# A decoder kernel: the first batch of the third attention prepared in the last memory step, and the memory drain placed among its first ten score slots

### Which function is being tuned?

```python
# second layer, each after a layer norm, added to the residual x
# memory (8 heads of 128): one gradient step per chunk, reads, then
vals = _rmsnorm(vals) * (mh_gamma + 1.0) * gate
x = x + shift(vals.reshape(b, n, h * dh) @ w_combine)
# third attention (16 heads of 16): queries from x, keys and values from the context
qp, kp, vp = (ln(x) @ Wq.T + bq, ctx @ Wk.T + bk, ctx @ Wv.T + bv)
scores = einsum('bhqd,bhkd->bhqk', qp, kp) / sqrt(16)
x = x + softmax(scores) @ vp @ Wo.T + bo
```

### What does the change do?

The first batch (G3 = 16 in the kernel's count) is normalised, transposed, projected and split within heads 0 to 6 of the last memory step; its keys and queries are stacked by SyncE from there. The root of the layer norm is computed for batches 0 to 5 in that step and for 6 and 7 in slots 0 to 2. The third attention starts at slot -10 rather than -26, and the memory drain is spread over slots -10 to -1. The transposed values move from the arena to `psums`; the drain's transposes use banks 2 and 3 in turn, its projection bank 5; the rows of ones are filled in three parts. The rest of the diff moves functions outward and renames them.

```diff
-        valsT = arena[:, 4096:6144].rearrange("p (h s) -> p h s", h=MH)
+        valsT = psums
+        DRAIN = -10
+        G3 = 2 * B
-            return range(-26, H * STREAM[first] + 24)
+            return range(DRAIN if first else -26, H * STREAM[first] + 24)
...
         def attention_dve(dve, first):
-            if first:
-                norm_dve(dve, NORM[first])
...
+                if first:
+                    if s in (DRAIN, DRAIN + 1):
+                        scale_values(dve, B - 1, 1, s - DRAIN)
+                    if s in (DRAIN + 1, DRAIN + 2):
+                        for u in range(2):
+                            scale_pair(dve, B - 1, 1, 2 * (s - DRAIN - 1) + u)
+                    if s == -1:
+                        add_read_values(dve, B - 1, bank[5])
+                        group_moments(dve, 4, 10)
+                    if 0 <= s < 3:
+                        group_root(dve, 10, s)
...
         def attention_pool(pool, first):
-                if s == -15 and first:
-                    pool.wait_ge(s_qpart, NPART * (base + 1))
-                    shift_ones(pool, 2)
+                if s == DRAIN and first:
+                    add_bias(pool, G3)
+                    pool.wait_ge(s_xb, B * BIASED[NORM[2]] + 1)
+                    pool.wait_ge(m_vp, MH * B)
+                    shift_ones(pool, 6144, 8192, 3)
...
         def attention_pe(pe, first):
+                if g == G3 and i == 0:
+                    pe.wait_ge(m_a1, 4 * MH * B)
+                    pe.wait_ge(m_yc, MH * B)
...
+                if first:
+                    if -8 <= s < -4:
+                        values_transposes(pe, B - 1, s + 8, 1, False, bank[2 + s % 2])
+                    if s == -4:
+                        pe.wait_ge(s_vta, 4 * B)
+                        combine_rows(B - 1, 0, bank[5])
+                    if s == -2:
+                        combine_rows(B - 1, 1, bank[5]).then_inc(s_my, 1)
...
         def attention_act(act, first):
-                norm_act(act, NORM[first], ACT.Exp)
+                nc.scalar.activation(tiny[:], ident[:, 0:1], ACT.Exp)
+                if first and -8 <= s < -4:
+                    copy_values_transposed(act, B - 1, s + 8, bank[2 + s % 2])
...
         def memory_dve(dve, n):
+                    if now and not nxt and i == 0:
+                        group_moments(dve, 4, 9)
+                        group_root(dve, 9, 0)
...
+                    if now and not nxt and i < 2:
+                        group_root(dve, 9, i + 1)
+                    if now and not nxt and i == 1:
+                        normalise_front(dve, G3)
+                    if now and not nxt and i in (5, 6):
+                        key_rest(dve, G3, i - 5)
...
-                if not now:
-                    scale_values(b - 1, 1 - par)
-                    for u in range(4):
-                        scale_pair(b - 1, 1 - par, u)
-                    add_residual(b - 1)
...
         def memory_pool(pool, n):
+                    if b + 1 == B and i in (3, 4):
+                        query_rest(pool, G3, i - 3)
+                    if b + 1 == B and i == 5:
+                        pool.wait_ge(m_t1, at(b, MH, i + 1))
+                        shift_ones(pool, 4096, 6144, 2)
...
         def memory_pe(pe, n):
+                    if now and not nxt and i == 2:
+                        front_transposes(pe, G3)
+                        context_transposes(pe, G3)
+                    if now and not nxt and i == 3:
+                        project_q(pe, G3)
+                    if now and not nxt and i == 4:
+                        project_k(pe, G3, bank[7])
+                    if now and not nxt and i == 5:
+                        project_v(pe, G3)
...
-                if not now:
-                    for u in range(4):
-                        values_transposes(b - 1, u, 1 - par, False)
-                    combine(b - 1, False)
...
         def memory_act(act, n):
+                    if now and not nxt and i == 2:
+                        copy_front(act, G3)
+                        copy_context(act, G3)
+                    if now and not nxt and i == 3:
+                        keep_queries(act, G3)
+                    if now and not nxt and i == 4:
+                        keep_keys(act, G3, bank[7])
+                        next_parts(act, G3, q_part, qT, s_qpart)
+                    if now and not nxt and i == 5:
+                        keep_values(act, G3)
+                        next_parts(act, G3, k_part, kT, s_kpart)
...
-                if not now:
-                    for u in range(4):
-                        copy_values_transposed(b - 1, u)
...
+        def first_stack_sync(sp):
+            sp.wait_ge(m_dpp, MH * (B - 1))
+            load_context(sp, G3)
+            for f in range(DH):
+                stack(sp, G3, f, (0, 1, 2), "k")
+            sp.wait_ge(s_vt, 4 * (B - 1))
+            for f in range(DH):
+                stack(sp, G3, f, (0, 1, 2), "q")
...
-            sp.wait_ge(s_res, B * 4)
+            first_stack_sync(sp)
             attention_sync(sp, 2)
...
-            pool.wait_ge(s_res, B * 4)
             attention_pool(pool, 2)
```

More of the change, by code:

```diff
@@ L270, in decoder_kernel @@
         BIASED = {0: 0, 1: 1, 2: 2, 4: 3, 5: 4}
-        ROOT = {4: 0}
         XN = {0: 0, 1: 1, 3: 2, 4: 3}
[L276 to L300, removed]
         def residual_stats(dve, b, n):
@@ L649, in ffn_load, with normalise_front @@
                 sp.dma_start(f_b1[:, E:E + 1], A[F + "sb1"].rearrange("(p o) -> p o", o=1), allow_slow_non_contiguous=True).then_inc(s_fw, 16)
+        def normalise_front(dve, g):
+            b = g % B
+            wait_past(dve, s_xT, counted(g))
+            for j in range(TJ):
+                nc.vector.tensor_scalar(xn[:, j, :], X[:, b * TJ + j, :], mv[:, b * TJ + j, 0:1],
+                                        rstd[:, b * TJ + j:b * TJ + j + 1], ALU.subtract, ALU.mult).then_inc(s_xn, 1)
@@ new lines, in group_moments, with group_root, rlink @@
+        def group_moments(dve, n, u):
+            lo, hi = (TJ * b for b in GROUPS[u])
+            dve.wait_ge(s_bst, NT * n + hi)
+            for t in range(lo, hi):
+                nc.vector.bn_aggr(mv[:, t, :], stats[:, t, :]).then_inc(s_agg, 1)
+            dve.wait_ge(s_agg, NT * n + hi)
+        def group_root(dve, u, part):
+            lo, hi = (TJ * b for b in GROUPS[u])
+            done = [0]
+            def rlink(engine_op, *args):
+                done[0] += 1
+                if (done[0] - 1) // 5 == part:
+                    engine_op(*args).then_inc(s_gr, 1)
+                    dve.wait_ge(s_gr, NROOT * u + done[0])
+            I32 = mybir.dt.int32
+            v, r, t_, h = (x[:, lo:hi] for x in (var_eps, rstd, newton, std))
+            rlink(nc.vector.tensor_scalar, v, mv[:, lo:hi, 1], LN_EPS, None, ALU.add)
+            rlink(nc.vector.tensor_scalar, r.bitcast(I32), v.bitcast(I32), 1, None, ALU.logical_shift_right)
+            rlink(nc.vector.tensor_scalar, r.bitcast(I32), r.bitcast(I32), -1.0, float(0x5F3759DF), ALU.mult, ALU.add)
+            rlink(nc.vector.tensor_scalar, h, v, -0.5, None, ALU.mult)
+            for _ in range(3):
+                rlink(nc.vector.tensor_tensor, t_, r, r, ALU.mult)
+                rlink(nc.vector.tensor_tensor, t_, t_, h, ALU.mult)
+                rlink(nc.vector.scalar_tensor_tensor, r, t_, 1.5, r, ALU.add, ALU.mult)
+            rlink(nc.vector.scalar_tensor_tensor, shifted_mean[:, lo:hi], mv[:, lo:hi, 0], -1.0, r, ALU.mult, ALU.mult)
+            assert done[0] == NROOT
@@ L651, in attention_dve, with key_rest @@
+        def key_rest(dve, g, p):
+            dve.wait_ge(s_kpart, NPART * g + 2 * p + 1)
+            if p == 0:
+                nc.vector.tensor_tensor(kT[:], kT[:], k_part[:, 0], ALU.subtract).then_inc(s_kpart, 1)
+            else:
+                nc.vector.tensor_tensor(k_part[:, 2], kT[:], k_part[:, 1], ALU.subtract).then_inc(s_kpart, 1)
         def attention_dve(dve, first):
-            if first:
-                norm_dve(dve, NORM[first])
             base = B * first
[L656 to L700, removed]
             def row_max(g, i):
@@ L1010, in xn_transpose, with context_transposes @@
             last.then_inc(s_xT, 1)
+        def context_transposes(pe, g):
+            c = g - B
+            base = 0 if g < G3 else G3
+            if g > base:
+                pe.wait_ge(s_vc, g)
+            wait_past(pe, s_shc, HEADS * (g - 2) + 4 if g - base >= 2 else HEADS * base)
+            pe.wait_ge(s_ctxs[c % 2], 16 * (c // 2 + 1))
+            if g == G3:
+                pe.wait_ge(s_gt, 2 * B)
+                pe.wait_ge(s_res, B * MEM + B - 2)
+            for m in range(DH):
+                for j in range(TJ):
+                    last = nc.tensor.transpose(bank[7][:, m * S + j * P:m * S + (j + 1) * P],
+                                               ctxs[:, c % 2, j, m * P:(m + 1) * P], ident[:])
```

(144 more changed lines are left out.)

318 lines of the change are left out of this document (112 added, 206 removed).

### What did one profiled run look like?

The page is one execution under the profiler, slowest core; times in us unless marked ns, Lnnn a source line. Parts: engine busy times, 40 slices in busy tenths (PEclk is TensorE's granted clock), DMA queues, the critical chain, the costliest instruction groups (busy, mean ns, idle before and its releaser), DMA issues.

```text
span 1783.4 us, 31317 instructions
## 1 busy us (share of the span) xinstructions
PE 1590.7 (89%) x10417; PEld 1215.6 (68%) x10417; DVE 993.2 (56%) x3337; ACT 694.9 (39%) x1678; POOL 552.9 (31%) x782
## 2 busy tenths in 40 slices
PE   4898999998739999959999999999997698898999
PEld 3566665665425767648889899899886455555887
DVE  6888888988841000136534444344353478878464
ACT  2555555564412121213334343343342355654422
POOL 3665555554640111022011010120100356553100
PEclk8999999999859999969999999999998799989999
DMA  7433432222123232330000000000000333220000
GB/s 164 121 100 102 122 101 60 76 58 75 64 78 112 76 135 89 132 127 1 1 1 1 2 1 1 2 1 1 1 1 0 82 106 88 56 60 2 12 19 18
DMA packets 140191, 100.26 MB, mean 56 GB/s; under 512 B 21878, under 2 KB 133555, under 8 KB 139776
## 3 DMA queue, kind: packets, MB, share of 16 engines
q1 hardware_dynamic: 131888, 89.54, 17.9%
q0 software_dynamic: 3072, 7.45, 1.1%
q10 hardware_dynamic: 5072, 1.26, 0.5%
HBM read 42.11 MB, written 18.91 MB: 34 GB/s over the span
## 4 chain that ended last, share of the span: by engine, by line
PE 55%; issue 6%; DVE 6%; POOL 5%; ACT 2%; DMA 1%; DVEq 0%; SPq 0%; POOLq 0%; ACTq 0%
PE bank L1542 6%; PE bank L1554 6%; PE bank L1885 5%; PE bank L614 3%; PE bank L604 3%; PE bank L1948 3%; PE bank L1980 3%; POOL psums L904 3%; PE bank L1923 2%; PE bank L1901 2%; PE bank L1978 2%; PE bank L1969 2%; PE bank L1921 2%; PE bank L1990 1%; PE bank L1910 1%
## 5 line engine op out<-in xcount | busy, mean ns | idle before, releaser
L904 POOL TENSOR_TENSOR psums<-arena 128x256 f32<-128x256 f32 x384 | 283.9, 745 | 277.9 <-ACT arena L1380 274.9
L1380 ACT ACTIVATE arena<-bank 128x512 f32<-128x512 f32 (+1 forms) x384 | 212.6, 561 | 277.7 <-PE bank L1107 249.5
L1837 POOL TENSOR_TENSOR arena<-arena,ones 128x256 f32<-128x256 f32 x64 | 46.4, 725 | 457.4 <-ACT arena L2070 457.3
L1088 PE MATMUL bank<-arena 96*128 96x256 bf16 (+1 forms) x768 | 146.7, 275 | 35.6 <-DMA arena<-k_part 15.2
L1107 PE MATMUL bank<-arena 98*128 98x256 bf16 (+1 forms) x768 | 143.7, 269 | 1.5 <-DMA arena<-shift_rows 0.8
L1088 PEld LDWEIGHTS bank<-arena 96*128 96x128 bf16 x768 | 57.7, 100 | 110.5 <-issue 32.8
L1885 PE MATMUL bank<-ctxs,arena 128*128 128x256 f32 (+1 forms) x512 | 120.6, 360 | 0.0
L1542 PE MATMUL bank<-oT,arena 128*128 128x512 f32 x256 | 113.8, 603 | 1.0 <-ACT oT L1566 1.0
L1554 PE MATMUL bank<-arena 128*128 128x256 f32 x512 | 112.6, 380 | 0.7 <-ACT arena L1573 0.7
L711 DVE CUSTOM_DVE_ANT_0 masked<-bank,kmask 128x256 bf16<-128x256 f32 x256 | 96.6, 418 | 28.3 <-PE bank L1088 26.6
L1695 DVE TENSOR_TENSOR arena<-bank,C 128x192 f32<-128x192 f32 x128 | 45.5, 355 | 115.9 <-PE bank L1911 113.2
(11 more groups left out here) (337 smaller groups left out, 3536.3 us busy)
## 6 DMA issues: line engine op xcount, KB each, us to landing
arena<-k_part SPq DMA_DIRECT2D x288, 64.0 KB, 2.4
arena<-q_part SPq DMA_DIRECT2D x282, 64.0 KB, 2.4
arena<-in_L_ffn_w SPq DMA_DIRECT2D x16, 1024.0 KB, 7.8
xe_rows<-arena SPq DMA_DIRECT2D x16, 257.0 KB, 3.9
arena<-xe_rows SPq DMA_DIRECT2D x16, 257.0 KB, 8.8
out_rows<-arena SPq DMA_DIRECT2D x16, 256.0 KB, 3.8
ctxs<-in_ctx SPq DMA_DIRECT2D x16, 256.0 KB, 3.0
arena<-in_L_attn_w_kv SPq DMA_DIRECT2D x2, 1024.0 KB, 4.9
```

The lines of the kernel that those rows point to most:

```text
L904: nc.gpsimd.tensor_tensor(psums[:, i % 8, :], probsT[:, i % 8, 0, :], probsT[:, i % 8, 1, :], ALU.add).then_inc(s_ps, 1)
L1088: last = nc.tensor.matmul(bank[i % 2][:, j * cols:(j + 1) * cols], qS[0:STACK, g % 2, head_of(i), j * P:(j + 1) * P], kS[0:STACK, g % 2, h ...
L1380: nc.scalar.activation(to, frm, ACT.Exp).then_inc(s_ex, 1)
```

### What were the times without the change?

| what | us |
|---|---|
| median of 3 runs (1779.48 to 1785.9) | 1782.9 |
| the profiled execution's own time | 1785.1 |
| its span in the profile | 1783.4 |
| TensorE busy in the span | 1590.7 (89%) |
| VectorE busy | 993.2 (56%) |
| ScalarE busy | 694.9 (39%) |
| GpSimd busy | 552.9 (31%) |

### What was predicted before the run?

The prediction took TensorE's idling for want of order between last memory read and slot 0 as the bound: 55.6 - 7.1 - 24 - 3 = 21.5 us saved, so about 1761 us, range 1754 to 1771.

### What happened to the run time?

The kernel now needs 1.0% less time.

| kernel | median us | ratio to the kernel before, 95% interval |
|---|---|---|
| before | 1784.4 (1779.48 to 1786.25) | |
| changed | 1765.6 (1762.18 to 1766.85) | 0.9895 [0.9872, 0.9917] |

The changed kernel is 18.8 us faster.

What follows compares the result with a forecast made beforehand.

Steps and rivals of the forecast that it cites:

- What bounded the time: From last memory read to slot 0, 55.6 us: TensorE has nothing to do for want of order, not of throughput.
- The matmuls moved into the memory step are paid there: Last memory step, TensorE full: first batch's two transposes (0.60 us each) and three projections (1.97 each) cost all 7.1 us.
- The ten slots with the drain between them take 24 us: Last read to slot 0: about 18.5 us of TensorE, about 16 of VectorE; 24 us taken with their mutual waits.
- VectorE's and ScalarE's added work costs 3 us: Work between the memory step's links, and the additional root in the first slots: 3 us added.
- the gain at slot 0 reaches the end: Behind slot 0 the order is unchanged, so the 21.5 us saved should reach the end.
- The strongest way to the other side: TensorE at half clock in drain, memory-step work 6 us: span grows about 3 us, to 1786; slower by over 0.3%: 0.04.

### Why was the prediction right, and where its terms were not?

The forecast was 1761 us, within 1754 to 1771, a saving of 21.5 us; the medians are 1765.6 and, in a second measurement, 1762.3 us.

**What bounded the time: right.** The prediction said that TensorE stood idle for want of order between the last memory read and slot 0 of the third attention (a slot is one head of one batch), 55.6 us in all: the drain (scaling, transposes and projection of the last batch's values), the first batch's preparation and the first ten slots of scores followed one another. This is the main cause of the gain: the stretch fell to 24.1 us, TensorE's idle time in it from 22.1 to 5.7 us and its busy time from 33.51 to 18.44 us. Of the 15.1 us of busy time, 7 are the first batch's matmuls, now in the memory step, and some 8 the clock: with the first batch prepared behind the last read again but beside the drain, the same matmuls (131 entries in either trace) took 25.24 us at a clock of 0.95 instead of 33.51 at 0.72.

**The matmuls moved into the memory step are paid there: right in kind, its size only by luck.** The forecast was 7.1 us, two transposes at 0.60 and three projections at 1.97 us, and the last read does end 7.3 us later (1371.55 instead of 1364.25). But two errors and a chance difference make up this number. From the common read, the last one of the seventh batch's seventh head and ahead of everything that the change moved or added (1281.87 us before, 1280.61 after), the last read starts 81.77 us later before the change and 90.33 after, so 8.6 us; a second trace of each kernel gives 81.78 and 90.31. With the first batch's matmuls taken out of the step again, and the root and the normalising left in it, the same distance is 84.64 us. So the matmuls cost 5.7 us, less than forecast, since they overlap one another and a projection adds 1.73 to 1.84 us to its head and not 1.97; the other 2.9 us are VectorE's, under the term on its added work below; and 1.3 us are a lead which the trace of the changed kernel has at the common read already, and which the change isn't shown to cause (six traces with the same code up to there reach it between 1279.36 and 1282.31 us).

**The ten slots with the drain between them take 24 us: right, in part by luck.** Measured 24.10, and 24.59 in a second trace. The forecast had 18.5 us of TensorE at full clock, and 18.44 were measured, but at a clock of 0.86; with a full clock it is 16.2 (24.11 less the 7.93 of the matmuls added in the run told next). The reason given, TensorE's and VectorE's work with mutual waits, shows as one wait of 4.9 us for VectorE's scaling chain, and the half clock behind that wait, which cost 1.9 us: with the wait filled by matmuls that nothing reads the clock stayed at 1.00 and the same transposes took 0.60 us instead of 1.12.

**VectorE's and ScalarE's added work costs 3 us, and the gain at slot 0 reaches the end: mis-sized.** This is the term that failed: 7.3 us were measured, 2.9 in the memory step and 4.4 in the first slots. In the memory step the root for six batches and the first batch's normalising stand in VectorE's list between operations for which TensorE waits, as its timeline of the changed kernel shows (the matmul of the first line came without a wait before, as the third line, of the kernel before, has it):

```profile
1297.90 0.44 PE L2066 MATMUL bank<-ident,arena 128*128 128x128 f32 x2 [0.72 <-DVE arena L1827]
1306.58 0.44 PE L2066 MATMUL bank<-ident,arena 128*128 128x128 f32 x2 [1.16 <-DVE arena L1827]
...
1297.67 0.40 PE L2012 MATMUL bank<-ident,arena 128*128 128x128 f32 x2
```

VectorE's timeline ahead of the second wait has the end of the normalising and then the operation that releases the matmul:

```profile
1305.46 0.73 DVE L631 TENSOR_SCALAR xn<-X,mv,rstd 128x256 f32<-128x256 f32 x2
1306.11 0.41 DVE L1827 SCALAR_TENSOR_TENSOR arena<-arena,bank 128x256 f32<-128x256 f32 x1
```

Slots 0 to 6 take 4.4 us longer (13.98 against 9.55). VectorE is busy there for 11.41 of 13.98 us, before for 6.10 of 9.55: the last batch's residual and its moments, and then the root's small operations, stand in its list between the row maxima that release the scores. VectorE's timeline of the changed kernel:

```profile
1395.93 0.68 DVE L1717 TENSOR_TENSOR X<-X,bank 128x512 f32<-128x512 f32 x1
1396.64 0.75 DVE L279 BATCH_NORM_STATS2 stats<-X 128x6 f32<-128x256 f32 x2
1397.43 0.38 DVE L639 BATCH_NORM_AGGREGATE mv<-stats 128x2 f32<-128x6 f32 x4
1397.84 1.29 DVE L669 TENSOR_TENSOR kT<-kT,k_part 128x512 f32<-128x512 f32 x1
1399.05 0.68 DVE L682 TENSOR_REDUCE row_top<-bank 128x2 f32<-128x512 f32 x1
1399.65 0.15 DVE L650 TENSOR_SCALAR var_eps<-mv 128x4 f32<-128x4 f32 x1
...
1401.86 0.35 DVE L650 TENSOR_TENSOR newton<-newton,std 128x4 f32<-128x4 f32 x1
1402.24 0.65 DVE L650 SCALAR_TENSOR_TENSOR rstd<-newton,rstd 128x4 f32<-128x4 f32 x1
...
1404.41 0.15 DVE L650 TENSOR_TENSOR newton<-rstd 128x4 f32<-128x4 f32 x1
1404.60 1.12 DVE L650 TENSOR_TENSOR newton<-newton,std 128x4 f32<-128x4 f32 x1
```

The maximum of 1399.05 starts 3.7 us after the one before it (1395.32), and TensorE waits 3.10 us for it, as its timeline shows:

```profile
1399.79 0.61 PE L1101 MATMUL bank<-arena 96*128 96x256 bf16 x2 [3.10 <-DVE row_top L682]
```

This wait stands ahead of the root; the residual, the moments and a subtraction of the key split fill it. With the root moved to slots 20 to 22, slots 0 to 6 took 11.13 us, but slots 16 to 24 took 16.90 instead of 13.19, and the time was the same (1763.28 against 1762.32 us, intervals overlapping). So about 2.9 of the 4.4 us are the root's operations on VectorE, which cost as much where they were moved to. With the root in place but the residual and the moments thirteen slots ahead of slot 0 (the first batch prepared beside the drain), slots 0 to 6 took 12.22 us, so another 1.8 us are these two. Together they account for the 4.4 us. TensorE's clock is lower there (0.63 against 0.82), but the half clock of the drain isn't the reason: with the drain's wait filled and the clock full up to slot 0, these slots still took 13.85 us.

The sum, from the common read to slot 6: -31.5 + 8.6 + 4.4 = -18.5 us, and -17.9 in a second pair of traces, against 21.5 forecast. The medians say -18.8, and -19.9 in a second measurement (ratio 0.9877 [0.9841, 0.9913]). The profiled pair says -23.0; of the excess 1.3 us lie ahead of the common read and 3.2 behind slot 6 (-6.8 in the attention, +3.6 in the expert layer), where the two traces run the same order with different spells of half clock. A second trace of the kernel before was 3.6 us quicker up to the end of the attention, and against it the difference is 20.0. What sets these spells isn't settled.

**Which part of the change carries the gain.** The prediction took it as one sum. From the common read to slot 6 the changed kernel takes 129.0 us (129.7 in its second trace) against 147.5 before. With the drain put back in one piece it is 133.9 us (1770.04 us in all, ratio 0.9925 [0.9902, 0.9948]); with the first batch's preparation taken out of the memory step but put beside the drain, 130.4 (1766.48 us, 0.9904 [0.9869, 0.9939]). So putting the drain among the ten slots is worth 4 to 5 us, and moving the preparation into the memory step only about 1 us, once the drain and the preparation fill each other's waits: it costs 5.7 us where TensorE is full, saves 8.3 to 8.8 in the stretch, and makes slots 0 to 6 longer by 1.8 to 2.0, since the last residual and its moments then stand in them. Each of these two runs keeps 13.6 us or more of the gain. What both have, and the kernel before lacks, is that the first batch no longer waits for the last batch's residual and for a norm of all batches at once; that this is what carries the gain is argued and not shown, as it was not tried what remains with neither, that is with the root, the context load and the residual's late place alone.

**The strongest way to the other side**, 1786 us, was half clock over the whole drain. The clock did fall, but to 0.86 on average instead of to half, and the drain's full stretches of matmuls ran at full speed.

### What carries over to other kernels?

Where one stage drains while the next one starts, put their chains side by side, so that each fills the other's waits: with the first batch's preparation beside the drain, and none of it in the memory step, 17.2 of 18.5 us were there. What makes it possible is to free the next stage's first piece from the last piece of this one; here the root of six batches was taken ahead of the last batch for it, and that cost 2.9 us. Work moved from a stretch with idle time into one in which the same engine is full is paid there (5.7 us here), so look first whether it can fill a wait where it is. Count the small operations of a second engine that land between the operations which release the first: 7.3 us were given back that way, in the memory step and in the first slots, and moving the root within the attention didn't help. And before a difference is put down to a change, look where two traces stand before the change acts: 1.3 us of this pair's difference were there already.

### What was not expected of the hardware?

Small operations of VectorE took the length of a GpSimd operation beside them. The root's product of 128x4 numbers took 0.15 us at 1404.41 and 1.12 us at 1404.60, and its end, 1405.72, is that of GpSimd's addition (1404.44 plus 1.26, 1405.70); the one of 1402.24 took 0.65 us and ends at 1402.89, with GpSimd's pair of 1401.47 plus 1.40 (1402.87). GpSimd's timeline of the changed kernel:

```profile
1401.47 1.40 POOL L889 TENSOR_TENSOR psums<-arena 128x256 f32<-128x256 f32 x2 [2.89 <-ACT arena L1405]
...
1404.44 1.26 POOL L870 TENSOR_TENSOR X<-X,bo 128x512 f32<-128x512 f32 x1
```

With the root in slots 20 to 22 the same product, newton times std of the third Newton step, started while GpSimd was idle and took 0.16 us. The operation behind it took 0.66 us and ends, at 1437.13, with the addition beside it (1436.37 plus 0.73, 1437.10). VectorE's and GpSimd's timelines of that run:

```profile
1436.28 0.16 DVE L650 TENSOR_TENSOR newton<-newton,std 128x4 f32<-128x4 f32 x1
1436.47 0.66 DVE L650 SCALAR_TENSOR_TENSOR rstd<-newton,rstd 128x4 f32<-128x4 f32 x1
...
1436.37 0.73 POOL L889 TENSOR_TENSOR psums<-arena 128x256 f32<-128x256 f32 x1 [5.94 <-ACT arena L1405]
```

An operation with one input waited too. With the first batch prepared beside the drain, the root's shift of 128x4 integers took 1.07 us instead of 0.17 and ends, at 1400.91, with GpSimd's subtraction (1399.74 plus 1.15, 1400.89):

```profile
1399.84 1.07 DVE L650 TENSOR_SCALAR rstd<-var_eps 128x4 int32<-128x4 int32 x1
...
1399.74 1.15 POOL L879 TENSOR_TENSOR q_part<-qT,q_part 128x512 bf16<-128x512 f32 x1
```

The Trainium skill (SBUF — State Buffer, SBUF: two separate sides) states that VectorE and GpSimd share one pair of ports as an exclusive lock, which a VectorE operation needs when it runs in a 2-port mode, or when it has two SBUF inputs and the GpSimd operation reads SBUF. By that rule the root's products wait beside an addition, and the traces agree (0.65 and 1.12 us against 0.15 and 0.16); the shift has one input, so by that rule its wait of 1.07 us wants a 2-port mode, and no row here tells in which mode it ran.
